# An attention, routing and expert kernel: new engine orders, the residual on VectorE, softmax divided after the sum, tokens and logits in one product

## What was changed

- Five groups are in flight: in stage s the engines work on groups s to s-4, and each engine's order within a stage is new.
- x is added by VectorE, out of the state product's PSUM bank, and no longer by an identity product on TensorE; ScalarE styles the keys' input from that sum.
- The exponentials are no longer divided by their sum ahead of the value products. The value sums are made with the undivided ones. The reciprocals of the sums are spread over the 8 channels of a head by ScalarE, transposed by TensorE, and VectorE multiplies the styled sums by them.
- The transposes of z to tokens and the gate product are one product, with the identity and the gate matrix side by side as the moving side.
- The ranks within a group take two products in place of five, with a small scan on VectorE ahead of them.
- The banks of PSUM are dealt out anew.

```diff
+            def residual(g):                          # VectorE
+                dve.wait_ge(s_o_ps, g + 1)
...
+                v.scalar_tensor_tensor(x2T[:, :], ps_b[:, :], vec[:, 5:6], x_in[g % 2][:, :], ALU.add, ALU.add).then_inc(s_x2_sb, 1)
-            def residual(g):                          # TensorE
-                pe.wait_ge(s_st_sb, g + 1)
-                mm(ps_b[:, :], ident[:, :], x_in[g % 2][:, :], start=True, stop=False)
-                mm(ps_b[:, :], matsT[:, 2, :], stT[:, :], start=False, stop=True).then_inc(s_o_ps, 1)
+            def head_out(g):
...
+                mm(ps_b[:, :], matsT[:, 2, :], stT[:, :], start=True, stop=True).then_inc(s_o_ps, 1)
-                affine4(x2s, ps_b, of(styles, 1, g), None, style_bo[:, g * G:(g + 1) * G]).then_inc(s_x2s_sb, 1)
-                a_(x2T[:, :], ps_b[:, :], ACT.Identity, bias=vec[:, 5:6]).then_inc(s_x2_sb, 1)
+                affine4(x2s, x2T, of(styles, 1, g), 0.0).then_inc(s_x2s_sb, 1)
...
-                tt(e3[:, :, :], e3[:, :, :], rinv[:, 3, :].unsqueeze(1).to_broadcast([P, H, H]), ALU.mult).then_inc(s_en3_sb, 1)
-                for k in range(G - 1):
-                    last = tt(ps_e[:, k, :, :], ps_e[:, k, :, :], rinv[:, k, :].unsqueeze(1).to_broadcast([P, H, H]), ALU.mult)
-                last.then_inc(s_en_ps, 1)
+                a_(rinv_d[:, :, :, :], rinv[:, :, :].unsqueeze(2).to_broadcast([P, G, D, H]), ACT.Copy).then_inc(s_rinv_d, 1)
...
+                for k in range(G):
+                    last = turn(ps_d[:, k * P:(k + 1) * P], rinv_d[:, k, :, :].rearrange("p d h -> p (d h)"))
+                last.then_inc(s_rinvT_ps, 1)
...
+                tt(attT[:, :], attS[:, :], ps_d, ALU.mult).then_inc(s_attT_sb, 1)
...
-                    last = mm(logits[:, k, :], zT[:, k * P:(k + 1) * P], gatew[:, :], start=True, stop=True)
-                last.then_inc(s_lg_ps, 1)
-                turn4(ps_d, zT).then_inc(s_zt_ps, 1)
+                    last = mm(zl[:, k, 0:C + NE], zT[:, k * P:(k + 1) * P], identg[:, :], start=True, stop=True)
+                last.then_inc(s_zt_ps, 1)
...
-                for k in range(1, G + 1):
-                    last = mm(ps_l[:, 64 + k * NE:64 + (G + 1) * NE], ones[:, :], oh[:, 0:(G + 1 - k) * NE], start=False, stop=k == G)
+                mm(rank_ps[:, :, 0:G + 1], lower[:, :], onehot[:, :, 1:G + 2], start=True, stop=False)
+                mm(rank_ps[:, :, 0:G + 1], ones[:, :], before[:, :, 0:G + 1], start=False, stop=True).then_inc(s_rank_ps, 1)
```

More of the change, by code:

```diff
@@ L34, in adaln_attn_ffn @@
     SKIP = 2 * T
+    ZS = 188
+    GX = G + 2
     SCALE = float(D) ** -0.5
@@ L45, in sem, with route @@
             return ctx.enter_context(nc.semaphore(name))
-        bank = [ctx.enter_context(nc.psum_tensor(f"bank{i}", [P, 512], F32)) for i in range(6)]
+        bank = [ctx.enter_context(nc.psum_tensor(f"bank{i}", [P, 512], F32)) for i in range(4)]
         ps_e = ctx.enter_context(nc.psum_tensor("ps_e", [P, G, H, H], F32))
-        ps_a, ps_b, ps_s, ps_av, ps_d, ps_l = bank
-        ps_h, ps_y = bank[0:3], [bank[3 + u][:, 0:P] for u in range(3)]
+        ps_zl = ctx.enter_context(nc.psum_tensor("ps_zl", [P, 1024], F32))
+        ps_a, ps_b, ps_s, ps_av = bank
+        ps_d = ps_zl[:, 0:512]
+        ps_h, ps_y = bank[0:3], [ps_av[:, 0:P], ps_zl[:, 0:P], ps_zl[:, 512:512 + P]]
         ps_z = ps_e[:, 0, 0:HALF, :].rearrange("p o h -> p (o h)")
[L53 to L58, removed]
+        zl = ps_zl[:, 0:4 * ZS].rearrange("p (k c) -> p k c", k=G)
+        z_tok, logits = zl[:, :, 0:C], zl[:, :, C:C + NE]
+        def route(at, n=G * NE):
+            return ps_zl[:, 4 * ZS + at:4 * ZS + at + n]
+        rank_ps = route(0, NE * GX).rearrange("p (e k) -> p e k", e=NE)
+        rank, hit, score = (route(64 + 32 * i).rearrange("p (k e) -> p k e", k=G) for i in range(3))
+        start_mask = route(160, NE * GX)
+        identg = sb("identg", [P, P + NE])
+        ident = identg[:, 0:P]
         lower = sb("lower", [P, P])
@@ L109, in adaln_attn_ffn @@
         rinv = sb("rinv", [P, G, H])
+        rinv_d = sb("rinv_d", [P, G, D, H])
         av = [sb(f"av{k}", [P, H, D, H]) for k in range(G)]
+        attS = sb("attS", [P, GT])
         attT = sb("attT", [P, GT])
@@ L118, in adaln_attn_ffn @@
         smin = sb("smin", [P, G])
-        onehot = sb("onehot", [P, G + 1, NE])
+        onehot = sb("onehot", [P, NE, GX])
+        before = sb("before", [P, NE, GX])
         mine = sb("mine", [P, G, NE])
@@ L167, in adaln_attn_ffn @@
         s_x2_sb = sem("x2_sb")
+        s_gate_sb = sem("gate_sb")
         s_x2t_ps = sem("x2t_ps")
@@ L187, in adaln_attn_ffn @@
         s_rinv_sb = sem("rinv_sb")
-        s_en3_sb = sem("en3_sb")
-        s_en_ps = sem("en_ps")
+        s_rinv_d = sem("rinv_d")
+        s_rinvT_ps = sem("rinvT_ps")
+        s_attS_sb = sem("attS_sb")
         s_av_sb = [sem(f"av_sb{k}") for k in range(G)]
@@ L360, in scatter @@
                                           rows[:, i, :], None).then_inc(s_scat, 16)
[L362 to L372, removed]
+            for s in range(NG + 5):
+                if 0 <= s - 1 < NG:
+                    opposite_products(s - 1)
+                    score_products(s - 1, 1)
+                if 0 <= s - 4 < NG:
+                    scatter(s - 4)
+                if 0 <= s - 1 < NG:
+                    last_value_products(s - 1)
+                if s < NG:
+                    gp.wait_ge(s_kext_sb, s + 1)
+                    score_products(s, 0)
             def send(i, u, n):
@@ L463, in score_tokens, with value_sums @@
                 last.then_inc(s_score_ps, 1)
-            def value_sums(g, k, first=False):
+            def value_sums(g, k):
                 pe.wait_ge(s_av_sb[k], g + 1)
-                if first and g:
-                    pe.wait_ge(s_attT_sb, g)
+                if g:
+                    pe.wait_ge(s_attS_sb, g)
                 for o in range(H):
@@ L472, in value_sums, with reciprocals @@
                 last.then_inc(s_av_ps[k], 1)
+            def reciprocals(g):
+                pe.wait_ge(s_rinv_d, g + 1)
+                if g:
+                    pe.wait_ge(s_z_rows, g)
+                    pe.wait_ge(s_hit_ps, g)
+                for k in range(G):
+                    last = turn(ps_d[:, k * P:(k + 1) * P], rinv_d[:, k, :, :].rearrange("p d h -> p (d h)"))
+                last.then_inc(s_rinvT_ps, 1)
             def out_product(g):
                 pe.wait_ge(s_attT_sb, g + 1)
-                if g:
-                    pe.wait_ge(s_z_rows, g)
-                mm(ps_d[:, :], matsT[:, 4, :], attT[:, :], start=True, stop=True).then_inc(s_z_ps, 1)
+                mm(ps_d, matsT[:, 4, :], attT[:, :], start=True, stop=True).then_inc(s_z_ps, 1)
             def gate_and_tokens(g):
@@ L492, in ranks @@
-                oh = onehot[:, :, :].rearrange("p k e -> p (k e)")
-                mm(ps_l[:, 64:64 + (G + 1) * NE], lower[:, :], oh, start=True, stop=False)
-                for k in range(1, G + 1):
-                    last = mm(ps_l[:, 64 + k * NE:64 + (G + 1) * NE], ones[:, :], oh[:, 0:(G + 1 - k) * NE], start=False, stop=k == G)
-                last.then_inc(s_rank_ps, 1)
-            head_product(0)
-            head_hidden(0)
-            pe.wait_ge(s_mir_ld, 16)
-            for s in range(NG + 2):
-                a, b, c = s, s - 1, s - 2
-                if a < NG:
-                    residual(a)
-                if c >= 0:
-                    out_product(c)
-                if a < NG:
[L508 to L513, removed]
+                pe.wait_ge(s_before_sb, g + 1)
@@ new lines, in ranks @@
+                mm(rank_ps[:, :, 0:G + 1], lower[:, :], onehot[:, :, 1:G + 2], start=True, stop=False)
+                mm(rank_ps[:, :, 0:G + 1], ones[:, :], before[:, :, 0:G + 1], start=False, stop=True).then_inc(s_rank_ps, 1)
+            pe.wait_ge(s_mir_ld, 16)
+            pe.wait_ge(s_gate_sb, 1)
+            for s in range(NG + 5):
+                a, b, c, d, e = s, s - 1, s - 2, s - 3, s - 4
+                if 0 <= b < NG:
+                    head_out(b)
+                if 0 <= e < NG:
+                    ranks(e)
+                if 0 <= c < NG:
+                    score_sums(c, 1)
+                if 0 <= d < NG:
+                    out_product(d)
+                if 0 <= c < NG:
+                    score_tokens(c, 1)
+                if 0 <= b < NG:
+                    tokens_x2(b)
+                    keys(b)
+                if 0 <= c < NG:
+                    value_sums(c, 0)
+                if a < NG:
+                    head_product(a)
+                if 0 <= d < NG:
+                    gate_and_tokens(d)
+                if 0 <= b < NG:
+                    tokens_keys(b)
+                if 0 <= c < NG:
+                    value_sums(c, 1)
+                    value_sums(c, 3)
+                    value_sums(c, 2)
+                if a < NG:
+                    head_hidden(a)
@@ L514, in _ @@
```

(152 more changed lines are left out.)

118 lines of the change are left out of this document (52 added, 66 removed).

## The program it belongs to

```python
def block(x, w):                                     # x 32x128x128, w 32x64
    y = clip(modulated(x, w) + bias, -256, 256)      # x*style @ weight.T * demod
    inp = mix * y + (1 - mix) * shift_one_token(y)
    h = relu(inp @ W_in.T + b_in)
    states = scan(state * decay + h)                 # along the tokens
    x = x + states @ W_out.T + b_out
    kx = modulated_linear(x, w, k_...)               # viewed as 16 heads of 8
    scores = einsum('bnhd,bnjd->bnhj', kx, kx) / sqrt(8)   # heads of one token
    A = softmax(scores, axis=-1)
    att = einsum('bnhj,bnjd->bnhd', A, kx)
    z = modulated_linear(att, w, o_...)
    probs = softmax(z @ gate_w)                      # 8 experts
    e = argmax(probs)
    ffn = probs[e] * (gelu(z @ w1[e] + b1[e]) @ w2[e] + b2[e])
    return x + ffn
```

## Where the time went without the edit

| what | before |
|---|---|
| median of three runs | 364.94 us |
| profiled execution, its time | 365.17 us |
| its span | 363.4 us |
| mean granted TensorE clock | 0.88 |
| TensorE busy | 280.4 us (77%) |
| VectorE busy | 207.2 us (57%) |
| ScalarE busy | 187.6 us (52%) |
| GpSimd busy | 167.0 us (46%) |
| chain that ended last | PE 61%, DVE 13%, ACT 11%, issue 5% |

### One profiled run, no edit

How to read it: one execution, slowest core, us unless ns; L and a number is a source line. 1 busy time by engine, 2 the same in 40 slices (tenths; PEclk the granted TensorE clock), 3 DMA queues, 4 the chain that set the end, 5 groups by cost and what they waited for, 6 DMA issues and landing times.

```text
span 363.4 us, 6471 instructions
## 1 busy us (share of the span) xinstructions
PE 280.4 (77%) x1875; PEld 238.3 (66%) x1876; DVE 207.2 (57%) x452; ACT 187.6 (52%) x507; POOL 167.0 (46%) x120
## 2 busy tenths in 40 slices
PE   3454849869889979789889979587409999999980
PEld 2123529648568668578568669476308999999970
DVE  2311593495684694774684693691513776767760
ACT  3445353475374384474473371412205888888850
POOL 3006248048367367466367358441510554454451
PEclk9998968999969989969969969959556999999995
DMA  6910010010110110210000000100452334434320
GB/s 178 422 63 0 0 32 0 1 31 0 50 39 2 31 57 2 52 53 0 35 25 0 31 29 0 61 0 0 134 116 51 92 93 102 101 94 102 96 55 0
DMA packets 17284, 20.27 MB, mean 56 GB/s; under 512 B 2982, under 2 KB 14186, under 8 KB 17008
## 3 DMA queue, kind: packets, MB, share of 16 engines
q1 hardware_dynamic: 13680, 12.78, 13.1%
q0 software_dynamic: 2784, 6.33, 5.1%
q10 hardware_dynamic: 800, 0.90, 0.9%
HBM read 12.48 MB, written 7.97 MB: 56 GB/s over the span
## 4 chain that ended last, share of the span: by engine, by line
PE 61%; DVE 13%; ACT 11%; issue 5%; DMA 4%; POOL 2%; SPq 0%; ACTq 0%; POOLq 0%; DVEq 0%
PE bank L391 27%; PE bank L553 10%; PE bank L547 9%; ACT x2s L590 3%; DVE ps_e L838 3%; DVE mx L832 3%; PE bank L433 3%; DVE ps_e L827 2%; PE bank L485 2%; PE bank L419 2%; ACT bank L625 1%; PE bank L412 1%; DMA expert_rows<-rows,pos 1%; ACT x2T L632 1%; PE ps_e L542 1%
## 5 line engine op out<-in xcount | busy, mean ns | idle before, releaser
L333 POOL TENSOR_TENSOR qk<-kext 128x1792 f32<-128x1792 f32 x16 | 55.1, 3445 | 40.3 <-ACT kext L651 40.3
L391 PE MATMUL bank<-ident,av 128*128 128x128 f32 x512 | 67.6, 295 | 1.3 <-DVE av L861 1.3
L391 PEld LDWEIGHTS bank<-ident,av 128*128 128x128 f32 x512 | 65.3, 155 | 5.0 <-issue 3.0
L378 POOL DMA_INDIRECT out_dram<-x2s,oid x39 | 38.3, 983 | 52.3 <-DVE x2s L978 51.6
L359 POOL DMA_INDIRECT expert_rows<-rows,pos x32 | 31.2, 976 | 61.9 <-DVE pos L904 54.6
L861 DVE TENSOR_TENSOR av<-ps_e,kext 128x2048 f32<-128x2048 f32 x24 | 54.7, 2285 | 0.3
L350 POOL TENSOR_TENSOR av<-e,kext 128x2048 f32<-128x2048 f32 x8 | 34.4, 4302 | 33.6 <-DVE e L850 33.6
L553 PE MATMUL bank<-w2s,av 128*128 x312 | 43.7, 284 | 0.8 <-ACT av L742 0.8
L547 PE MATMUL bank<-zt,w1t 128*128 128x128 f32 x312 | 43.3, 284 | 0.7 <-ACT zt L737 0.7
L547 PEld LDWEIGHTS bank<-zt,w1t 128*128 128x128 f32 x312 | 39.7, 200 | 1.4 <-ACT zt L737 1.4
L553 PEld LDWEIGHTS bank<-w2s,av 128*128 128x128 f32 x312 | 38.6, 195 | 2.0 <-issue 1.0
(11 more groups left out here) (129 smaller groups left out, 486.6 us busy)
## 6 DMA issues: line engine op xcount, KB each, us to landing
rest<-expert_rows SPq DMA_DIRECT2D x39, 65.0 KB
zin<-expert_rows SPq DMA_DIRECT2D x39, 64.0 KB
w1s<-in_w_dram SPq DMA_DIRECT2D x1, 2048.0 KB, 7.6
w2s<-in_w_dram SPq DMA_DIRECT2D x1, 2048.0 KB, 12.2
x_in<-in_xT_dram SPq DMA_DIRECT2D x7, 256.0 KB, 2.7
expert_rows<-tail SPq DMA_DIRECT2D x5, 129.0 KB, 3.9
out_dram<-x2s,oid POOLq DMA_INDIRECT x39
expert_rows<-tail ACTq DMA_DIRECT2D x4, 129.0 KB, 4.5
```

Of the source, the lines that this page charges most:

```text
L333: gp.tensor_tensor(dst, q, qo, ALU.mult).then_inc(s_qk_sb, 1)
L378: gp.indirect_dma_start(out_rows, bass.IndirectOffsetOnAxis(ap=oid[u][:, 0:1], axis=0), orow[u], None, bounds_check=T - 1, oob_is_err=Fals ...
L391: return mm(dst, src, ident[:, :], is_transpose=True, start=start, stop=stop)
```

## On the chip

New time over old: 0.845, so faster.

The changed kernel takes 308.9 us (median of four runs, 308.03 to 310.19), the kernel before beside it 366.5 us: a ratio of 0.845 with a 95% interval of 0.838 to 0.853, 15.5% faster. One of the four runs of the kernel before, 369.51 us, was a slow one and is left out of the ratio, which is why the ratio is not that of the two medians.

A forecast was written before the change was run, and what follows sets the result against it. The prediction took the order of work to set the group period, TensorE the nearest bound. A period of 22.3 us instead of 26.25 saves 28 us over seven, the deeper pipeline costs 4: 365 - 28 + 4 = 341 us, range 327 to 358.

The forecast's parts named there:

- The order sets the period, with TensorE the nearest bound: Attention and routing groups: no engine is full in a group's 26.25 us; TensorE is busiest at 22.5 us per group.
- its wait for x2T: TensorE's largest idle time, before the transposes of x2T: 17.7 us over six groups, 2.95 each, behind state product, VectorE and ScalarE.
- 22.5 - 1.7 = 20.8 us of TensorE work: TensorE per group: loses identity product (1.04), token transposes (0.92), some 0.7 of ranks; gains reciprocal transposes (0.92).
- 1.5 us of idle time instead of 3.7: TensorE per group, with three or more groups to draw on: idle falls to 1.5 us, so a period of 22.3 us.
- The deeper pipeline gives 4 us back: Both ends of the group pipeline: more stages with few groups in them, estimated to cost 4 us of the gain.
- VectorE loses the divisions and gains two passes, about even: VectorE per group: loses divisions (1.1 us and one more of e3), gains two passes over 512 columns, about even.
- The way to a slower time: In-order engines wait across five groups, period stays 26 us, deeper pipeline costs about 10: 375 us; chance 0.09 for slower by over 2%.

## Afterwards

### Why the prediction was wrong

The prediction said 341 us with 327 to 358; it was 308.9 us. The direction was right, and the gain was 58 us where 24 were forecast.

**The main cause.** The gain comes from the new order together with the late softmax division: all the changed operations in the old order took 375.2 us, the new order with the division ahead of the value products 384.2 us, the kernel before 366.5 us, both together 308.9 us. The work taken off TensorE is a small part: with it put back the kernel took 313.9 us. Dividing after the value sums lets GpSimd's quarter of the value products start as soon as its exponentials exist, and VectorE's first value product stand a stage earlier; the new order is laid out around both. That the start of GpSimd's product sets the time is shown by holding it back with one added wait in the otherwise unchanged kernel: until the sums of the exponentials are there, 348.9 us; until their reciprocals, 375.2 us. Moving only VectorE's first value product to the next stage cost 27.5 us (336.4 us).

**The order sets the period, with TensorE the nearest bound; its wait for x2T (x with the state product added) is the largest to win back.** Right. No engine was full before (TensorE 22.6 of 26.25 us a group); after, TensorE is busy for 19.45 of 20.16 us, and its wait for x2T, 2.95 us a group, has left the list. The reading of what stood in front of that wait was off: the prediction had the chain start at the state product, but that product ended at 125.94 us and ScalarE began to style its result at 127.34, since it stood behind the exponentials, and they behind VectorE's maxima and differences. The chain of waits of the kernel before, start us, us, what:

```profile
125.96 0.78 DVE ps_e L838 x2
...
127.04 0.38 ACT ps_e L671
127.42 1.42 ACT x2s L590 x4
128.84 0.59 ACT x2T L632
...
129.47 1.10 PE bank L391 x4
```

With TensorE's removed work put back it is busy for 20.81 of 20.85 us: a bound close by, as said.

**"22.5 - 1.7 = 20.8 us of TensorE work."** Too high by 1.4 us, and for a reason that the sum did not hold. The removed operations were worth less than said: put back, they cost 1.4 us of busy time, not 2.7, and the transposes of the reciprocals cost about 0.4 on the chain, not 0.9, so 0.9 to 1.0 us net and not 1.7. The rest of the fall from 22.6 to 19.45 us, some 2.2 us by subtraction, goes to the clock: before, a group's period had a granted clock of 0.87 to 0.93, after it 1.00. The keys' product shows it, right behind the wait that went away; from 129.47 to 132.30 us, behind 2.66 us of waiting, the granted clock was 0.51. By line, from 80 to 150 us, before:

```profile
L433 PE MATMUL bank<-x2s,pars 128*128 128x512 f32 x4 | 3.8, 1062 | 0.0
```

and after:

```profile
L446 PE MATMUL bank<-x2s,pars 128*128 128x512 f32 x8 | 4.1, 600 | 0.0
```

A piece takes 1062 ns behind an idle stretch and 600 ns where TensorE never stops; these are the two levels, 1.2 and 2.4 GHz. This term was mis-sized by 1.4 us a group: 2.2 for the clock less 0.8 for the operations. I had costed busy time at what it measured, and busy time with waits in between is partly slow time. The Trainium skill states the rule, page "TensorE: Matmul & The Clock Gate", Part 1: "the default state is throttled, and activity releases the throttle". By that rule, the trace agrees: with the waits gone the clock stays at 1.00.

**"1.5 us of idle time instead of 3.7."** It is 0.7 us. With the step above this makes 20.2 us in a full period where 22.3 were forecast, and 19.7 over all seven: 7 x 2.6 = 18 us of the 32 us that were missed.

**"The deeper pipeline gives 4 us back."** Wrong in sign. From the last state scan to the expert table the kernel takes 52.7 us instead of 61.8, 9.1 us less; that is the other 13 us. The end of the group part is one group's chain of dependences, not a count of stages. The late division shortened it in the new order alone: with the changed operations in the old order this end took 62.2 us, with the division by halves ahead of the value products in the new order 63.2 us. In the chain of waits before, the last group's value sums came in one piece behind its first value product:

```profile
240.54 9.65 PE bank L391 x64
```

and after, the chain meets TensorE there only for what is left when GpSimd's product ends:

```profile
189.48 2.23 PE bank L406 x19
```

**"VectorE loses the divisions and gains two passes, about even."** In busy time roughly so: 17.4 us a group before, 18.1 after. But the sum priced the division only by its work. Its place, between the exponentials and everything that needs them, was worth up to 54 us: with the division ahead of the value products, done by halves so that every other operation kept its place, the kernel took 363.3 us. VectorE's added work is in that number too, but the two runs that only held GpSimd's product back, by 3.1 and 6.5 us, added none and took 348.9 and 375.2 us. In the kernel before, the division was not on the chain shown above, which went from the exponentials on to ScalarE's x2s and x2T; once the new order had taken that wait away, the loop through GpSimd's product was the next to bind. That is the step that failed most: I gave the gain to the order and treated the late division as neutral.

**The way to a slower time** (engines that wait on each other across five groups, 375 us) did not occur in the changed kernel, but the same order does wait in such a way with the division first: 384.2 us, TensorE waiting 8.5 us a group for VectorE. The Trainium skill, page "PSUM — Partial Sum Buffer", section "Engine vs sequencer instructions", says that the queues of ScalarE, VectorE and GpSimd are strict FIFO and that matmuls start in program order; by that rule, the runs agree: one VectorE instruction moved behind three other operations cost 27.5 us.

What stays open: how much of the 58 us the old operations would reach in the order that suits them best, since they were run in two orders only, and what the late division alone would do in the old order. In the run with all changed operations in the old order, VectorE also waited 3.7 us a group for ScalarE to copy the tokens, which the merged tokens and logits bring with them, so its 375.2 us is not the worth of the late division there.

### What to carry to other kernels

Price an operation by its place before its duration: look for the loop from one group to the next through all engines, and ask which operation in it could be done on the sums afterwards. A new order and a change that frees an operation from the loop can each bring nothing alone (375.2 and 384.2 us here, against 366.5) and much together (308.9 us), so test them as a pair before dropping either. When a wait in front of TensorE goes, add what the clock gives back: the slow matmuls right behind the wait are the measure of it.

### What the runs showed of the hardware

The same TensorE work of one period, 144 instructions from scan to scan, kept TensorE busy for 19.3 to 19.6 us at a granted clock of 1.00, for 20.8 us at 0.93 (VectorE's first value product moved to the next stage) and for 21.2 to 22.0 us at 0.87 to 0.88 (GpSimd's product held back). The row of the middle one:

```profile
106.94:131.00 24.06, 20.82 (x144) 17.18 (x143) 18.46 (x32) 14.23 (x38) 15.88 (x9) 0.93 0.10 35
```

So an idle microsecond in front of TensorE costs more than itself, which is part of why the two delays of GpSimd's product cost more than their length. With that product held back until the sums are there, TensorE waits 3.77 us, and the 32 transposes right behind the wait take 6.42 us, with a granted clock of 0.50 in the first half and 0.64 in the second; in the changed kernel the same 32 take 3.71 us behind 0.60 us of waiting, at 1.00. Timeline of the held-back run:

```profile
127.72 6.42 PE L407 MATMUL bank<-identg,av 128*128 128x128 f32 x32 [3.77 <-POOL av L366]
```

In a period of the changed kernel 112 of TensorE's instructions are transposes, and the granted clock is 1.00 from 80 to 150 us. The Trainium skill, page "TensorE: Matmul & The Clock Gate", Part 4, reports that in one kernel the full rate did not engage for transposes; here, with products between them, the measurement differs and decides.
